# Two-layer graph network on one core: h rectified and split by groups of four tiles in the count stage, late padding cleared behind the next targets, variances in the key stage's last gap

## The chip, the cores and the metric

One NeuronCore of a Trainium2 chip. The metric is the device time of one launch in microseconds (us). The kernel before took 950.18 us, the median of 3 runs (948.94 to 950.89). One execution, with its own time, was also taken by the hardware profiler; it is the source of every row below.

## The reference, cut to what matters

```
src, dst = concat([_s, _d, loop]), concat([_d, _s, loop])     # 103125 edges over 3125 nodes
order = argsort(dst); src, dst = src[order], dst[order]       # edges sorted by target

h = relu(layernorm(x))                                        # x: 3125 x 64
agg  = segment_sum(h[src] + edge_attr, dst)                   # edge_attr: 103125 x 64
mean = agg / max(degree, 1)
g = relu(batchnorm(((1 + eps) * h + mean) @ W1 + b1))
x = x + relu(batchnorm(g @ W2 + b2))
h = relu(layernorm(x))
x = x + (three Chebyshev layers of K = 6 over the same edges, each with relu, plus h)
```

A Chebyshev layer multiplies by the scaled adjacency matrix five times. The kernel therefore builds the matrix of edge counts, 3125 x 3125 in f16, once in SBUF (tile `C`), and uses it for the segment sums too.

## The kernel before, in words

The 3125 nodes are G = 25 tiles of T = 125. The phases are blocks of five instruction streams (TensorE `pe`, VectorE `dve`, ScalarE `act`, GpSimd `pool`, SyncE `sp`), each in the order of the code; semaphores (`wait_ge`, `then_inc`) are all that orders one stream against another. Nothing else plans the work.

**Key stage (`keys_phase`).** It loads the edge lists, makes one key of target and source per edge, stores the keys, finds at which row of edges each target tile begins, and gathers the keys by five indirect DMAs on GpSimd (blocks j = 0 to NB - 1 = 4, tile `kw`, L288). For each block DVE splits the keys into digits (L435 to L440), TensorE turns them, and ACT copies them to `digits` (`copy_digits`, L268). `count` checks the digits, blocks 0 to 3 in one call and block 4 in another (L427, L428). Beside this the layer norm of x is prepared: DVE sums x, ACT makes the 25 squares (L343, semaphore `squared`), DVE reduces them to variances behind block 1 (L443, `var_a`), ACT takes the root (`layernorm_root`, L228, `std_a`), and DVE makes reciprocal and scaled mean at the end (`scales_made`). A phase ends when all streams are through.

**Count stage (`sorted_counts`).** For each target tile i of 125 nodes, in five groups g = 0 to 4 (NG = 5):
- DVE makes one-hot rows of the group's digits by one comparison (`group`, L688, tile `hot`, two slots), so it waits until TensorE has used the slot of two groups before (`groups_used`). Behind group 0 it turns the tile's target numbers `dk` into `rel` (`targets`, L701), behind groups 1 and 2 it makes the one-hot rows `oe` of the edge features' targets (`hots`, L710), and behind groups 2 to 4 it joins the sums of tile i - 2.
- TensorE multiplies the one-hot rows into counts (`group`, L757, 10 matmuls), and after group 3 the one-hot rows `oe` with the edge features `fx` (`features`, 88 matmuls, L770).
- ACT moves the counts of each group into `C` (`move_group`, L808).
- For the finished tile i - 1 TensorE, spread over the same groups in seven chunks of four tiles (NCH = 7, CHUNK = 4, the last of one tile; `chunks_at` gives chunk 0, chunk 1, chunks 2 and 3, chunk 4, chunks 5 and 6), multiplies `C` with `hs` to sum h over the edges (`sum_and_turn`, L510), and turns `C` by identity matmuls (L516) in two PSUM banks; ACT stores each turned chunk (`store_turned`, L536), and TensorE waits for the bank's store of two chunks before.
- SP loads the edge features of tile i + 2 as soon as TensorE has used those of tile i (`load_features`, L632, four DMAs), and GpSimd the target numbers of tile i + 2 as soon as DVE has made `rel` of tile i (`load_targets`, L623, four DMAs).

`hs` is h, scaled, as a sum of two f16 parts: ACT rectifies tile by tile (`relu_tiles`, L464, five tiles behind each group of tile 0), then `upper_parts` copies all 25 tiles to f16 in one instruction (L471); DVE subtracts for the lower part in one instruction (`lower_parts`, L479), which stands in its stream behind group 0 of tile 1. TensorE waits for it (`lower_made`) before group 0 of tile 1. h goes to DRAM as well (`store_h`, L486), in SP's stream behind the features of tile 1 and ahead of those of tile 2. x and h lie in the memory of `C`'s last four tiles (HELD = 4) until then, so the padding columns of these four are cleared (L674, semaphore `zeros_set`) only when `lower_made` and the store of h are through. In GpSimd's stream this clearing stands ahead of all target loads from tile 2 on. TensorE's loop over pairs of tiles asks for `zeros_set` = 2 at each pair's end.

`general_counts` is the other branch, for inputs whose edges don't fit the sorted plan; a flag chooses. It isn't taken here. The perceptron and Chebyshev phases follow and are the same in both kernels.

Of the kernel before, what the change touches and what calls it, by code (L numbers as in the profile page):

```python
# [22 lines left out]
ALU = mybir.AluOpType  # L23
# [208 lines left out]
def keys_phase(nc, s, b, A, sem, q, hw):  # L232
# [37 lines left out]
    with nc.Block() as block:  # L270
# [58 lines left out]
        @block.scalar  # L329
        def _(act):  # L330
            rows = A.dst[0:full * EPP].rearrange("(p c) -> p c", c=EPP)
            act.dma_start(b.dsti[0:LATE, :], rows[0:LATE, :]).then_inc(dsts_in, 16)
            act.wait_ge(pads_set, 2)
            act.dma_start(b.dsti[LATE:full, :], rows[LATE:, :]).then_inc(dsts_in, 16)
            tail = A.dst[full * EPP:E].rearrange("(p c) -> p c", p=1)
            act.dma_start(b.dsti[full:full + 1, 0:rest], tail).then_inc(dsts_in, 16)
            load_edges(act, A.src, b.srci, srcs_in)
            act.dma_start(tiles3(b.xa[:, :], D), A.x.rearrange("(i p) c -> p i c", p=T)).then_inc(x_in, 16)

            act.wait_ge(x_in, 16)  # L340
            act.wait_ge(mean_made, 1)
            for i in range(G):
                nc.scalar.activation(b.sqa[:, i * D:(i + 1) * D], b.xa[:, i * D:(i + 1) * D], ACT.Square,  # L343
                                     bias=b.sta[:, i:i + 1]).then_inc(squared, 1)
            layernorm_root(nc, act, s, b, b.sta, var_a, std_a)
            for j in range(NB):
                act.wait_ge(turned, j + 1)
                copy_digits(nc.scalar, j)

        @block.vector  # L350
        def _(dve):
# [79 lines left out]
            for j in range(NB):  # L431
                cols = slice(j * W, (j + 1) * W)
                kw, md, lod, m16, l16 = (t[0:T, cols] for t in (b.kw, b.md, b.lod, b.m16, b.l16))
                dve.wait_ge(gathered[j], 16)
                link(nc.vector.tensor_scalar(kw, kw, b.wkey0[0:T, j:j + 1], float(-T), ALU.subtract, ALU.max))  # L435
                link(nc.vector.tensor_scalar(md, kw, float(T * P), 1.0 / T, ALU.min, ALU.mult))
                nc.vector.tensor_scalar(m16, md, MAGIC, MAGIC, ALU.add, ALU.subtract).then_inc(digits_made, 1)
                dve.wait_ge(digits_made, 2 * j + 1)
                link(nc.vector.scalar_tensor_tensor(lod, m16, -float(T), kw, ALU.mult, ALU.add))
                nc.vector.tensor_scalar(l16, lod, float(T // 2), float(P), ALU.add, ALU.min).then_inc(digits_made, 1)  # L440
                if j == 1:
                    dve.wait_ge(squared, G)
                    nc.vector.tensor_reduce(var, tiles3(b.sqa[:, :], D), AX.X, ALU.add).then_inc(var_a, 1)  # L443
                if j == NB - 2:
                    count(0, NB - 1, 0)
            count(NB - 1, NB, 1)
            dve.wait_ge(std_a, 1)
            link(nc.vector.reciprocal(rstd, root))
# [16 lines left out]
                             scale=b.sta[:, 3 * s.G + i:3 * s.G + i + 1]).then_inc(hw.h_made, 1)  # L465


def upper_parts(nc, s, b, act, hw):

    act.wait_ge(hw.h_made, s.G)  # L470
    nc.scalar.activation(tiles3(b.hs[:, :], s.HW)[:, :, 0:s.D], tiles3(b.xca[:, :], s.D), ACT.Copy,  # L471
                         scale=HSCALE).then_inc(hw.upper_made, 1)


def lower_parts(nc, s, b, dve, hw):

    dve.wait_ge(hw.upper_made, 1)
    hs3 = tiles3(b.hs[:, :], s.HW)
    nc.vector.scalar_tensor_tensor(hs3[:, :, s.D:2 * s.D], tiles3(b.xca[:, :], s.D), HSCALE, hs3[:, :, 0:s.D], ALU.mult,  # L479
                                   ALU.subtract).then_inc(hw.lower_made, 1)  # L480


def store_h(s, b, sp, hw):
# [152 lines left out]
def sorted_counts(nc, s, b, A, q, w, hw):  # L636
# [11 lines left out]
        return (odd + g) % GSLOTS  # L648


    def by_pairs(engine, step):

        with engine.Fori(1, (G - 1) // 2) as pair:
            step(2 * pair, 0)
            step(2 * pair + 1, 1)
        step(G - 1, 0)
# [12 lines left out]

    def gpsimd(pool):  # L670
        nc.gpsimd.memset(block_pads(s, b, 0, G - HELD), 0.0).then_inc(q.zeros_set, 1)
        pool.wait_ge(hw.lower_made, 1)
        pool.wait_ge(hw.h_stored, 16)
        nc.gpsimd.memset(block_pads(s, b, G - HELD, G), 0.0).then_inc(q.zeros_set, 1)  # L674

        def load(i, odd):

            pool.wait_ge(q.rel_made, i + 1)
            load_targets(pool, s, b, A, i, odd, q)
        by_pairs(pool, load)  # L680

    def vector(dve):
        both_iotas = tiles3(b.iotas[:, :], 2).rearrange("p (t r) h -> p t r h", t=2)
# [30 lines left out]
        def tile(i, odd, pair, joins=True):  # L714
            for g in range(NG):
                group(i, odd, g)
                if g == 0 and not joins and odd:
                    lower_parts(nc, s, b, dve, hw)
                if g == 0:
                    targets(i, odd, pair)  # L720
                if g in (1, 2):
                    hots(i, g - 1)
                if joins and g == 2:
                    join_sums(nc, s, b, dve, i - 2, q)
                if joins and g == 3:
# [17 lines left out]
    def tensor(pe):  # L743
# [37 lines left out]
        def next_tile(j, odd, pair):  # L781

            for g in range(NG):
                group(j + 1, odd, g)
                for n in chunks_at(g, s.NCH):
                    sum_and_turn(nc, s, b, pe, j, n, q)
                if g == 3:
                    features(j + 1, odd, pair)
            if not odd:
                pe.wait_ge(q.zeros_set, 2)  # L790

        pe.wait_ge(hw.lower_made, 1)
        with pe.Fori(0, (G - 1) // 2) as pair:
            next_tile(2 * pair, 1, pair)
            next_tile(2 * pair + 1, 0, pair + 1)
        for n in range(s.NCH):
            sum_and_turn(nc, s, b, pe, G - 1, n, q)
        degrees(nc, s, b, range(FIRST_DEGREES))

    def scalar(act):  # L800
# [27 lines left out]
        start_counts(act, q)  # L828
        for g in range(NG):
            move_group(0, 0, g)  # L830
            relu_tiles(nc, s, b, act, hw, chunks_at(g, G))
        upper_parts(nc, s, b, act, hw)
        next_tile(0, 0)
        next_tile(1, 1)
        with act.Fori(1, (G - 3) // 2) as pair:
# [45 lines left out]
def general_counts(nc, s, b, A, q, ahead, w, hw):  # L881
# [35 lines left out]
    def gpsimd(pool):  # L917
        for landed in (ahead.dk_in0, ahead.dk_in1):
            pool.wait_ge(landed, 16 * len(FC))
        nc.gpsimd.memset(b.zeros[:, :], 0.0).then_inc(q.zeros_set, 1)  # L920
        pool.wait_ge(hw.lower_made, 1)
        pool.wait_ge(hw.h_stored, 16)
        nc.gpsimd.memset(block_pads(s, b, 0, G), 0.0).then_inc(q.zeros_set, 1)

    def vector(dve):
        lower_parts(nc, s, b, dve, hw)
        chain = Chain(dve, q.dve_own)
        first, iota = b.gen[:, 2:3], tiles3(b.iotas[:, 2 * P:], 2)[:, 0:T, 0]
        chain.link(nc.vector.memset(b.gen[:, :], 0.0))
# [31 lines left out]
    def tensor(pe):  # L961
# [32 lines left out]
            for n in range(s.NCH):  # L994
                sum_and_turn(nc, s, b, pe, i, n, q)
        pe.sem_inc(q.feats_used, 1)
        pe.wait_ge(hw.lower_made, 1)
        steps(pe, Step(add, before=open_tile, after=close_tile))
        degrees(nc, s, b, range(FIRST_DEGREES))

    def scalar(act):
        relu_tiles(nc, s, b, act, hw, range(G))
        upper_parts(nc, s, b, act, hw)
        start_counts(act, q)
        with act.Fori(0, G) as i:
            act.wait_ge(q.groups_used, i + 1)
# [682 lines left out]
```

## Time and profile before

| | |
|---|---|
| median of 3 runs | 950.18 us (948.94 to 950.89) |
| the profiled execution | 949.4 us, span 947.7 us |
| busy, share of the span | PE 848.4 us (90%), DVE 683.1 (72%), ACT 307.9 (32%), POOL 72.1 (8%) |
| granted TensorE clock, mean | 0.963 |
| edge feature loads | 100 DMAs, median 3.6 to 3.8 us to landing |

"Busy" is the time in which an engine executes; the span runs from the first to the last instruction. The key stage is the first 39 us of the span and the count stage the stretch from 39 to about 297 us. PE is TensorE's matmul, PEld its weight load, POOL is GpSimd, a q behind an engine's name is its queue of DMA or register instructions. L757 is line 757 of the kernel.

### The profile page before, as it was taken

The numbers are of one execution on the slowest core, as the hardware profiler recorded it, in microseconds if no ns is written. First come the engines' busy times: TensorE is split into PE (matmuls) and PEld (weight loads), VectorE is DVE, ScalarE is ACT, GpSimd is POOL, SyncE is SP. The second block draws the span as 40 slices with busy tenths as digits, with TensorE's granted clock in tenths as the row PEclk, the third lists the DMA queues.
The fourth block names the chain that finished last, engine by engine and source line by source line (L and its number), as shares of the span: only waits on it lengthen the run. The fifth ranks groups of instructions, "written<-read, shape, count | busy, mean of one in ns | idle before, by whom it ended". The sixth has DMA issues, their size and how long they took to land.

```text
span 947.7 us, 24324 instructions
## 1 busy us (share of the span) xinstructions
PE 848.4 (90%) x8837; PEld 534.8 (56%) x8837; DVE 683.1 (72%) x1624; ACT 307.9 (32%) x715; POOL 72.1 (8%) x139
## 2 busy tenths in 40 slices
PE   2367888888887889999999999999999999999997
PEld 1157777777777465455455554554555545555554
DVE  7859999999994476667667766666667666676664
ACT  1565767677675633111111122111101211111111
POOL 2212212122210200000000000000000000000000
PEclk9988999999999567999999999999999999999999
DMA  4443545454451300000000000000000000000001
GB/s 115 128 119 122 169 127 169 137 157 152 141 167 40 64 1 3 0 2 1 1 1 1 1 1 1 1 1 1 1 1 1 1 1 1 1 1 1 1 6 29
DMA packets 29861, 44.25 MB, mean 47 GB/s; under 512 B 15875, under 2 KB 16031, under 8 KB 29798
## 3 DMA queue, kind: packets, MB, share of 16 engines
q1 hardware_dynamic: 22200, 39.88, 13.3%
q0 software_dynamic: 4224, 1.90, 1.5%
q10 hardware_dynamic: 3374, 1.63, 0.7%
q8 instruction: 40, 0.66, 0.3%
q14 instruction: 23, 0.19, 0.1%
HBM read 41.26 MB, written 2.12 MB: 46 GB/s over the span
## 4 chain that ended last, share of the span: by engine, by line
PE 60%; DVE 1%; ACT 1%; issue 1%
PE ps L1338 52%; PE ps L1321 4%; PE ps L1356 3%; PE ps L1024 1%; DVE sum L1534 1%; ACT other L1457 0%; ACT hN L1444 0%; ACT bB L1444 0%; DVE ua L1594 0%; DVE ua L1572 0%; DVE hc L1597 0%; ACT hTp L1432 0%
## 5 line engine op out<-in xcount | busy, mean ns | idle before, releaser
L1338 PE MATMUL ps<-C,vs 125*128 125x500 f16 (+1 forms) x2625 | 515.8, 352 | 0.0
L1338 PEld LDWEIGHTS ps<-C,vs 125*128 125x128 f16 x2625 | 240.0, 98 | 239.1 <-issue 1.6
L1457 ACT ACTIVATE other<-ps 64x250 f32<-64x250 f32 (+1 forms) x195 | 71.4, 366 | 428.5 <-PE ps L1338 427.4
L688 DVE TENSOR_TENSOR hot<-digits,iotas 128x2560 f16<-128x2560 f16 x125 | 185.0, 1482 | 8.8 <-PE ps L757 7.1
L1534 DVE TENSOR_TENSOR sum<-ps,other 64x250 f32<-64x250 f32 (+1 forms) x195 | 78.9, 405 | 124.7 <-ACT other L1457 122.8
L757 PE MATMUL ps<-hot 128*128 128x125 f16 x1250 | 98.5, 225 | 36.6 <-DVE hot L688 29.4
L808 ACT ACTIVATE C<-ps 125x625 f32 (+1 forms) x125 | 89.9, 719 | 66.4 <-PE ps L757 65.0
L757 PEld LDWEIGHTS ps<-hot 128*128 128x128 f16 x1250 | 78.8, 100 | 49.2 <-issue 24.5
L536 ACT ACTIVATE C<-ps 125x500 f32 (+3 forms) x175 | 88.7, 540 | 16.6 <-PE ps L516 16.2
L510 PE MATMUL ps<-hs,C 125*128 125x129 f16 x625 | 71.3, 225 | 15.3 <-ACT stageh L543 15.3
L1572 DVE TENSOR_TENSOR ua<-ps,gv 125x256 f32<-125x256 f32 (+1 forms) x105 | 41.2, 392 | 36.5 <-PE ps L1356 36.1
L623 POOL DMA_DIRECT2D dk<-in_dst_dram x100 | 53.6, 537 | 160.9 <-issue 160.9
L516 PE MATMUL ps<-ident,C 125*128 125x125 f16 x625 | 61.8, 222 | 0.2
L510 PEld LDWEIGHTS ps<-hs,C 125*128 (+1 forms) x625 | 47.1, 99 | 21.2 <-issue 18.0
L1356 PE MATMUL ps<-identf,sum 128*125 128x128 f32 (+1 forms) x210 | 45.0, 296 | 2.8 <-ACT bB L1444 1.2
L1291 POOL PARTITION_ALL_REDUCE mx<-mx x15 | 5.3, 355 | 543.2 <-DVE mx L1563 543.2
L1552 DVE TENSOR_TENSOR vs<-ua,vs 125x256 f16<-125x256 f32 (+1 forms) x105 | 41.7, 397 | 3.6
L710 DVE TENSOR_TENSOR oe<-rel,iotas 128x704 f32<-128x704 f32 x50 | 44.2, 884 | 0.0
L1321 PE MATMUL ps<-Vt,hTp 64*125 64x128 f32 x450 | 43.9, 304 | 0.1
L1356 PEld LDWEIGHTS ps<-identf,sum 128*125 128x125 f32 (+1 forms) x210 | 34.0, 187 | 16.6 <-issue 4.1
L1321 PEld LDWEIGHTS ps<-Vt,hTp 64*125 64x125 f32 x450 | 31.6, 190 | 19.1 <-issue 16.4
L516 PEld LDWEIGHTS ps<-ident,C 125*128 (+1 forms) x625 | 41.3, 99 | 1.7 <-ACT C L536 0.6
(188 smaller groups left out, 618.7 us busy)
## 6 DMA issues: line engine op xcount, KB each, us to landing
fx<-in_edge_attr_dram SPq DMA_DIRECT2D x50, 352.0 KB, 3.6
fx<-in_edge_attr_dram SPq DMA_DIRECT2D x25, 384.0 KB, 3.8
fx<-in_edge_attr_dram SPq DMA_DIRECT2D x25, 320.0 KB, 3.6
dk<-in_dst_dram POOLq DMA_DIRECT2D x50, 5.5 KB, 3.3
xa<-in_x_dram ACTq DMA_DIRECT2D x1, 781.2 KB
h_dram<-xca SPq DMA_DIRECT2D x1, 781.2 KB
hin<-h_dram SPq DMA_DIRECT2D x1, 781.2 KB
hc<-in_x_dram SPq DMA_DIRECT2D x1, 781.2 KB
```

What stands on the lines that cost most here:

```text
L510: nc.tensor.matmul(b.ps[0:P, SUMS * BANK:SUMS * BANK + s.HW], b.C[:, ds(i * s.NP + k * T, P)], b.hs[:, k * s.HW:(k + 1) * s.HW], start=(k ...
L516: last = nc.tensor.matmul(b.ps[0:P, at:at + T], b.C[:, ds(i * s.NP + k * T, P)], b.ident16[0:T, 0:T], start=True, stop=True)
L536: nc.scalar.activation(b.C[:, ds(i * s.NP + k0 * T, kn * T)], b.ps[0:T, at:at + kn * T], ACT.Copy).then_inc(q.c_stored, 1)
L623: sp.dma_start(dk[:, FAT[j]:FAT[j] + n], A.dst[ds(first, P * n)].rearrange("(p c) -> p c", p=P)).then_inc(landed, 16)
L688: return nc.vector.tensor_tensor(nc_to, digit.unsqueeze(3).broadcast_to([P, blocks, 2, P, HALF]), both_iotas.unsqueeze(1).broadcast_to([P, ...
L757: last = nc.tensor.matmul(b.ps[0:P, at:at + M], o_l[:, :, h], o_m[:, :, h], start=(h == 0), stop=(h == HALF - 1))
L808: nc.scalar.activation(to, counts, ACT.Copy).then_inc(q.bt_made, 1)
L1321: last = nc.tensor.matmul(ps[0:T, at:at + 2 * D], b.hTp[rows, tile * T:(tile + 1) * T], b.Vt[rows, weights:weights + 2 * D], start=True, s ...
L1338: last = nc.tensor.matmul(ps[:, at:at + kn * T], source[:, k * 2 * D:(k + 1) * 2 * D], b.C[:, k * s.NP + k0 * T:k * s.NP + (k0 + kn) * T], ...
L1356: last = nc.tensor.matmul(to, total[n % 2][0:rows, k * T:(k + 1) * T], b.identf[0:rows, 0:rows], start=True, stop=True, is_transpose=(rows ...
L1457: last = nc.scalar.activation(other[n % 2][to_row:to_row + D, 0:w], ps[row:row + D, at + k * T:at + k * T + w], ACT.Copy)
L1534: last = nc.vector.tensor_tensor(total[n % 2][row:row + D, 0:w], ps[row:row + D, at + k * T:at + k * T + w], other[n % 2][row:row + D, 0:w ...
```

## The change

In the key stage the reduction to variances moves from behind block 1 to behind block 3 (NB - 2), the check of blocks 0 to 3 moves from there to behind block 4, and ACT takes the root ahead of block 4's digits instead of ahead of all digits. In the count stage `upper_parts` and `lower_parts` work on one chunk of four tiles. ACT rectifies and splits chunks 0 to 4 behind the five groups of tile 0, and chunks 5 and 6 behind the first two moves of tile 1. DVE makes the lower parts behind the groups of tile 1, and TensorE waits for each chunk's lower part at its sum: the wait stands in the half of the loop body for odd tiles, so it is met in every pair. GpSimd loads the target numbers of tiles 2 and 3 before it clears the late padding, and TensorE's loop is cut in two, with the one wait for `zeros_set` = 2 between the halves.

```diff
@@ keys_phase, ACT
-            layernorm_root(nc, act, s, b, b.sta, var_a, std_a)
             for j in range(NB):
+                if j == NB - 1:
+                    layernorm_root(nc, act, s, b, b.sta, var_a, std_a)
                 act.wait_ge(turned, j + 1)
                 copy_digits(nc.scalar, j)
@@ keys_phase, DVE, in the loop over the blocks j
-                if j == 1:
+                if j == NB - 2:
                     dve.wait_ge(squared, G)
                     nc.vector.tensor_reduce(var, tiles3(b.sqa[:, :], D), AX.X, ALU.add).then_inc(var_a, 1)
-                if j == NB - 2:
-                    count(0, NB - 1, 0)
+            count(0, NB - 1, 0)
             count(NB - 1, NB, 1)
@@
-def upper_parts(nc, s, b, act, hw):
-    act.wait_ge(hw.h_made, s.G)
-    nc.scalar.activation(tiles3(b.hs[:, :], s.HW)[:, :, 0:s.D], tiles3(b.xca[:, :], s.D), ACT.Copy,
+def upper_parts(nc, s, b, act, hw, n):
+    k0, kn = s.chunks[n]
+    relu_tiles(nc, s, b, act, hw, range(k0, k0 + kn))
+    act.wait_ge(hw.h_made, k0 + kn)
+    nc.scalar.activation(tiles3(b.hs[:, :], s.HW)[:, k0:k0 + kn, 0:s.D], tiles3(b.xca[:, :], s.D)[:, k0:k0 + kn], ACT.Copy,
                          scale=HSCALE).then_inc(hw.upper_made, 1)
-def lower_parts(nc, s, b, dve, hw):
-    dve.wait_ge(hw.upper_made, 1)
-    hs3 = tiles3(b.hs[:, :], s.HW)
+def lower_parts(nc, s, b, dve, hw, n):
+    k0, kn = s.chunks[n]
+    dve.wait_ge(hw.upper_made, n + 1)
+    hs3 = tiles3(b.hs[:, :], s.HW)[:, k0:k0 + kn]
...
@@ sorted_counts, GpSimd
         nc.gpsimd.memset(block_pads(s, b, 0, G - HELD), 0.0).then_inc(q.zeros_set, 1)
-        pool.wait_ge(hw.lower_made, 1)
+        load(2, 0)
+        load(3, 1)
+        pool.wait_ge(hw.lower_made, s.NCH)
         pool.wait_ge(hw.h_stored, 16)
         nc.gpsimd.memset(block_pads(s, b, G - HELD, G), 0.0).then_inc(q.zeros_set, 1)
...
-        by_pairs(pool, load)
+        by_pairs(pool, load, 2)
@@ sorted_counts, DVE, behind each group of tile 1
-                if g == 0 and not joins and odd:
-                    lower_parts(nc, s, b, dve, hw)
+                if not joins and odd:
+                    for n in chunks_at(g, s.NCH):
+                        lower_parts(nc, s, b, dve, hw, n)
@@ sorted_counts, TensorE
                 for n in chunks_at(g, s.NCH):
+                    if odd:
+                        pe.wait_ge(hw.lower_made, n + 1)
                     sum_and_turn(nc, s, b, pe, j, n, q)
...
-            if not odd:
-                pe.wait_ge(q.zeros_set, 2)
-
-        pe.wait_ge(hw.lower_made, 1)
-        with pe.Fori(0, (G - 1) // 2) as pair:
+        def two_tiles(pair):
             next_tile(2 * pair, 1, pair)
             next_tile(2 * pair + 1, 0, pair + 1)
+        with pe.Fori(0, (G - 1) // 4) as pair:
+            two_tiles(pair)
+        pe.wait_ge(q.zeros_set, 2)
+        with pe.Fori((G - 1) // 4, (G - 1) // 2) as pair:
+            two_tiles(pair)
@@ sorted_counts, ACT
                 move_group(j + 1, 1 - odd, g)
+                if isinstance(j, int) and j == 0 and NG + g < s.NCH:
+                    upper_parts(nc, s, b, act, hw, NG + g)
...
             move_group(0, 0, g)
-            relu_tiles(nc, s, b, act, hw, chunks_at(g, G))
-        upper_parts(nc, s, b, act, hw)
+            upper_parts(nc, s, b, act, hw, g)
```

`general_counts` gets the same calls, chunk by chunk.

## Rows read from the trace of the kernel before

**Rows 1.** Windows: stretch, length; busy us of each engine (instructions); granted clock, DMA share, GB/s.
```profile
50.00:52.00 2.00, 1.99 (x42) 1.65 (x30) 0.00 (x0) 1.40 (x5) 0.00 (x0) 1.00 0.00 0
...
56.00:58.00 2.00, 0.00 (x0) 0.00 (x0) 2.00 (x3) 0.00 (x0) 0.00 (x0) 0.50 0.45 144
...
101.70:111.50 9.80, 8.47 (x193) 7.44 (x191) 9.44 (x13) 6.83 (x14) 2.14 (x4) 1.00 0.48 150
```
**Rows 2.** Timeline of DVE, count stage: start, us, instruction, count [idle before, releaser].
```profile
39.43 1.49 DVE L688 TENSOR_TENSOR hot<-digits,iotas 128x2560 f16<-128x2560 f16 x1 [1.75 <-PEq L744]
...
42.42 0.88 DVE L710 TENSOR_TENSOR oe<-rel,iotas 128x704 f32<-128x704 f32 x1
...
45.42 4.37 DVE L688 TENSOR_TENSOR hot<-digits,iotas 128x2560 f16<-128x2560 f16 x3
56.00 1.83 DVE L479 SCALAR_TENSOR_TENSOR hs<-xca,hs 125x1600 f16<-125x1600 f32 x1 [6.20 <-ACT hs L471]
...
71.99 0.26 DVE L701 SCALAR_TENSOR_TENSOR rel<-dk,tfirst,goff 128x44 f32<-128x44 int32 x1 [5.38 <-DMA dk<-in_dst_dram]
...
82.39 1.49 DVE L688 TENSOR_TENSOR hot<-digits,iotas 128x2560 f16<-128x2560 f16 x1 [0.73 <-PE ps L757]
...
92.14 1.49 DVE L688 TENSOR_TENSOR hot<-digits,iotas 128x2560 f16<-128x2560 f16 x1 [0.32 <-PE ps L757]
```
**Rows 3.** Timeline of ACT, tile 0 of the count stage.
```profile
42.32 0.72 ACT L808 ACTIVATE C<-ps 125x625 f16<-125x625 f32 x1 [5.03 <-PE ps L757]
...
52.03 0.71 ACT L808 ACTIVATE C<-ps 125x625 f16<-125x625 f32 x1 [0.63 <-PE ps L757]
52.63 1.75 ACT L464 ACTIVATE xca<-xa,sta 125x64 f32<-125x64 f32 x5
54.41 1.55 ACT L471 ACTIVATE hs<-xca 125x1600 f16<-125x1600 f32 x1
```
**Rows 4.** Timeline of TensorE, count stage.
```profile
50.91 1.08 PE L757 MATMUL ps<-hot 128*128 128x125 f16 x10
58.23 1.21 PE L757 MATMUL ps<-hot 128*128 128x125 f16 x10 [6.23 <-DVE hs L479]
...
62.55 0.40 PE L510 MATMUL ps<-hs,C 125*128 125x129 f16 x4
62.79 0.38 PE L516 MATMUL ps<-ident,C 125*128 125x125 f16 x4
...
89.76 1.54 PE L770 MATMUL ps<-fx,oe 128*32 128x64 f32 x88
```
**Rows 5.** Timeline of GpSimd: the clearing of the late padding.
```profile
63.56 0.12 POOL L674 MEMSET C<- 125x12 f16 x1 [24.53 <-DMA h_dram<-xca]
```
**Rows 6.** Timeline of SP's queue: the store of h.
```profile
54.41 0.34 SPq L486 DMA_DIRECT2D h_dram<-xca  x1
```
**Rows 7.** Tile fx from 56 to 57.5 and 62 to 64: ns, starts; us to landing.
```profile
L632 SPq DMA_DIRECT2D fx<-in_edge_attr_dram x1: 345/345/345, 56.7 to 56.7; - x1
...
L632 SPq DMA_DIRECT2D fx<-in_edge_attr_dram x1: 333/333/333, 63.2 to 63.2; - x1
...
DMA to landing us min/median/max: 4.5/4.5/4.5
```
**Rows 8.** Timeline of DVE, key stage: variances, blocks 2 and 3, the last.
```profile
27.34 1.82 DVE L443 TENSOR_REDUCE sta<-sqa 125x25 f32<-125x1600 f32 x1 [2.26 <-ACT sqa L343]
29.08 0.34 DVE L435 TENSOR_SCALAR kw<-kw,wkey 125x256 f32<-125x256 f32 x1
...
30.78 0.34 DVE L435 TENSOR_SCALAR kw<-kw,wkey 125x256 f32<-125x256 f32 x1
...
37.53 0.15 DVE L454 TENSOR_TENSOR flag<-flagf 1x1 int32<-1x1 f32 x1
```
**Rows 9.** Tile kw, gathers of blocks 2, 3 and 4, in that order.
```profile
L288 POOL DMA_INDIRECT kw<-key_dram,rowidx x3: 1207/1207/1212, 20.0 to 23.0; - x3
...
DMA to landing us min/median/max: 4.9/6.3/7.3
```

More of the change, by code:

```diff
@@ L465, in relu_tiles @@
                              scale=b.sta[:, 3 * s.G + i:3 * s.G + i + 1]).then_inc(hw.h_made, 1)
-def upper_parts(nc, s, b, act, hw):
-    act.wait_ge(hw.h_made, s.G)
-    nc.scalar.activation(tiles3(b.hs[:, :], s.HW)[:, :, 0:s.D], tiles3(b.xca[:, :], s.D), ACT.Copy,
-                         scale=HSCALE).then_inc(hw.upper_made, 1)
-def lower_parts(nc, s, b, dve, hw):
-    dve.wait_ge(hw.upper_made, 1)
-    hs3 = tiles3(b.hs[:, :], s.HW)
-    nc.vector.scalar_tensor_tensor(hs3[:, :, s.D:2 * s.D], tiles3(b.xca[:, :], s.D), HSCALE, hs3[:, :, 0:s.D], ALU.mult,
-                                   ALU.subtract).then_inc(hw.lower_made, 1)
+def upper_parts(nc, s, b, act, hw, n):
[3 more added lines that the diff above has]
+    nc.scalar.activation(tiles3(b.hs[:, :], s.HW)[:, k0:k0 + kn, 0:s.D], tiles3(b.xca[:, :], s.D)[:, k0:k0 + kn], ACT.Copy,
+                         scale=HSCALE).then_inc(hw.upper_made, 1)
+def lower_parts(nc, s, b, dve, hw, n):
+    k0, kn = s.chunks[n]
+    dve.wait_ge(hw.upper_made, n + 1)
+    hs3 = tiles3(b.hs[:, :], s.HW)[:, k0:k0 + kn]
+    nc.vector.scalar_tensor_tensor(hs3[:, :, s.D:2 * s.D], tiles3(b.xca[:, :], s.D)[:, k0:k0 + kn], HSCALE, hs3[:, :, 0:s.D],
+                                   ALU.mult, ALU.subtract).then_inc(hw.lower_made, 1)
 def store_h(s, b, sp, hw):
@@ L648, in slot_of, with by_pairs @@
         return (odd + g) % GSLOTS
-    def by_pairs(engine, step):
-        with engine.Fori(1, (G - 1) // 2) as pair:
+    def by_pairs(engine, step, first=1):
+        with engine.Fori(first, (G - 1) // 2) as pair:
             step(2 * pair, 0)
@@ L671, in gpsimd @@
         nc.gpsimd.memset(block_pads(s, b, 0, G - HELD), 0.0).then_inc(q.zeros_set, 1)
-        pool.wait_ge(hw.lower_made, 1)
-        pool.wait_ge(hw.h_stored, 16)
-        nc.gpsimd.memset(block_pads(s, b, G - HELD, G), 0.0).then_inc(q.zeros_set, 1)
         def load(i, odd):
@@ L679, in load @@
             load_targets(pool, s, b, A, i, odd, q)
-        by_pairs(pool, load)
+        load(2, 0)
+        load(3, 1)
+        pool.wait_ge(hw.lower_made, s.NCH)
+        pool.wait_ge(hw.h_stored, 16)
+        nc.gpsimd.memset(block_pads(s, b, G - HELD, G), 0.0).then_inc(q.zeros_set, 1)
+        by_pairs(pool, load, 2)
     def vector(dve):
@@ L920, in gpsimd @@
         nc.gpsimd.memset(b.zeros[:, :], 0.0).then_inc(q.zeros_set, 1)
-        pool.wait_ge(hw.lower_made, 1)
+        pool.wait_ge(hw.lower_made, s.NCH)
         pool.wait_ge(hw.h_stored, 16)
@@ L925, in vector @@
     def vector(dve):
-        lower_parts(nc, s, b, dve, hw)
+        for n in range(s.NCH):
+            lower_parts(nc, s, b, dve, hw, n)
         chain = Chain(dve, q.dve_own)
@@ L996, in tensor @@
         pe.sem_inc(q.feats_used, 1)
-        pe.wait_ge(hw.lower_made, 1)
+        pe.wait_ge(hw.lower_made, s.NCH)
         steps(pe, Step(add, before=open_tile, after=close_tile))
@@ L1001, in scalar @@
     def scalar(act):
-        relu_tiles(nc, s, b, act, hw, range(G))
-        upper_parts(nc, s, b, act, hw)
+        for n in range(s.NCH):
+            upper_parts(nc, s, b, act, hw, n)
         start_counts(act, q)
```

## The prediction

> **What bounds the kernel now.** I read the busy time by stretch first, then each engine's instructions in order of time around the two places that the edits touch, and last the landing times of the transfers there. In a settled stretch of the count stage DVE is busy 9.44 of 9.80 us and TensorE 8.47 of 9.80 at full clock [rows 1]. So DVE paces this stage, and one tile costs what lies between two equal points of it: 92.14 - 82.39 = 9.75 us, of which it waits about 0.3 us for TensorE's last group of the tile before [rows 2]. What can be won is therefore DVE's standing time. There are two long stops before that rhythm starts. At 56.00 DVE has stood 6.20 us for ACT's `hs`, and the row of that ACT instruction explains why: all 25 rectified tiles come first (the last five at 52.63), then one 1.55 us copy at 54.41 [rows 2, 3]. TensorE stands 6.23 us for DVE's half of it [rows 4]. At 71.99 DVE has stood 5.38 us for the target numbers `dk` of tile 2, which GpSimd could issue only after its memset at 63.56, for which it had waited 24.53 us on the store of h [rows 2, 5]. In the key stage DVE stands 2.26 us for the squares [rows 8]. Everything after the counts follows in a chain and is not touched, so what is won by tile 3 stays won unless something new is late.
>
> **Count stage, before any shift from the key stage.** All times here are on the old time line; I build the new one from old durations.
> - ACT. A group's move takes 0.60 us (52.03 to 52.63), a rectified tile 1.75/5 = 0.35 [rows 3]. The 256-column piece of the scaled copy isn't in the trace: pro rata it is 1.55 x 256/1600 = 0.25 us, and on the line from 0.35 us at 64 columns to 1.55 at 1600 it is 0.50. I take 0.40, nearer to that line because it has a fixed part. A turn is 0.60 + 4 x 0.35 + 0.40 = 2.40 us. Four of them from 42.32 end at 51.92, just ahead of the fifth move, which waits for TensorE until 52.03 as before [rows 3]. So the chunks stand ready at 44.7, 47.1, 49.5, 51.9 and 54.4. Then come the move of tile 1's first group (55.0), chunk 5 (56.8), one stored block of 500 columns where a move writes 625 (at most 0.60; 0.55, so 57.4), the next move (58.0) and tile 24 (58.3). All of h is there 3.9 us later than before (54.41 [rows 3]); the sums don't see that, the store does.
> - DVE. Its three comparisons from 45.42 end at 49.79; chunk 0 is ready by then. A 256-column piece of the lower part is 1.83 x 256/1600 = 0.29 us pro rata and at most 0.55 with a whole small instruction (0.26) as fixed cost; I take 0.36 [rows 2]. The next comparison waits for TensorE's last group of tile 0 (50.91 + 1.08 = 52.0 [rows 4]), and starts at 52.15. With 1.44 us from comparison to comparison ((4.37 - 1.49)/2) and 0.80 for half of the one-hots [rows 2], tile 1 runs 52.15, 54.75, 57.7, 59.5 and, after seven pieces in all, the first comparison of tile 2 ends at 62.9. With the 0.2 of the targets DVE stands at 63.1 before the second comparison of tile 2. TensorE's last group of tile 1 ends at 62.7 by the same count, with a wait of 0.7 us for ACT's second stored block at 59.0, so DVE is just the later one.
> - GpSimd. The targets of tile 2 now wait only for the targets of tile 0 (before 42) and land before 50, those of tile 3 before 60. The 5.38 us stop goes. In its place the loads of tile 4 wait for the store: it took 54.41 to 63.56 [rows 5, 6], so 58.3 + 9.15 = 67.5; from the memset to DVE's use it was 71.99 - 63.56 = 8.4 us, so 76, against a need at 63 + 2 x 9.75 = 82.5. Hidden by 6 us. The pads of the last tiles are waited for once, twelve tiles on. Hidden.
> - So the same comparison that stood at 72.25 (71.99 + 0.26 [rows 2]) comes at 63.1, and the next tile's, 82.39 before, could come at 63.1 + 9.75 = 72.8: 9.6 us earlier.
> - What is late next: SP. It holds the edge features of tile 2 behind the store of h. In the trace the store is issued at 54.41, and the first of these four loads is issued at 56.7, the last at 63.2, and that lands 4.5 us later, 67.7: 13.3 us after the store [rows 6, 7]. The store now starts at 58.3, so they land at 71.6. TensorE takes them 89.76 - 82.39 = 7.37 us after that second comparison [rows 2, 4], so it would want them at 63.1 + 7.4 = 70.5. It waits 1.1 us, and DVE, which has 0.3 us per tile to spare at most and waits for the group behind them, gets all of it. I cost the count stage at 9.6 - 1.1 = 8.5 us.
> - TensorE's loop. In 12 of the 24 turns it waits seven times for a semaphore long reached. A sum of four and the turn behind it, which has such a wait between, lie 62.79 - 62.55 = 0.24 us apart, against 4 x 129 columns at 2.4 GHz = 0.215 [rows 4]: 0.025 us. One in seven lies on the chain to DVE: 12 x 0.025 = 0.3 us. If all 84 did, 2.1 us. The cut of the loop in two happens once; no such boundary is in the trace. The nearest is the 1.75 us at the stage's entry [rows 2], and the least is nothing; I take 0.1.
>
> **The splitting rule.** The row says what one whole instruction costs, 1.55 us for 1600 columns on ACT and 1.83 on DVE [rows 2, 3]; no row has a piece. The Trainium skill (VectorE: DVE Perf Modes, "The TRN2 errata — SBUF-src ops pay a fixed extra latency per instruction") speaks against this edit: many small tiles pay a fixed cost each, and it gives 224 cycles + columns at 1.2 GHz on ScalarE and 58 + columns at 0.96 GHz on VectorE. By it, as an estimate, a piece is 0.40 and 0.33 us, the whole 1.52 and 1.73, which this trace bears out to 6%; the splitting then costs 1.1 us on ACT and 0.5 on DVE, and the sum stays as it is.
>
> **Key stage.** DVE reached its wait at 25.08 (27.34 - 2.26). Now it goes on with block 2, 1.70 us (29.08 to 30.78), to 26.8 [rows 8]. Its keys, asked for at 20.0, land 4.9 us later, in time; block 3's, asked for at 21.5, after 6.3, at 27.8 [rows 9]: a new wait of 1.0 us. Block 3 ends at 29.5, the variance's 1.74 us at 31.3, after the last gather (23.0 + 7.3 = 30.3 [rows 9]). From here all work is as before. Of 2.26 us standing time 1.0 comes back: DVE's last instruction here, 37.53, comes 1.2 us earlier. The root is made behind block 3's digits on ACT, 0.3 us and a table load after the variance, by about 33, and DVE asks for it at 35.5; a second table load would be hidden too. TensorE's and ACT's last digits are done by 34. The count of all four blocks only changes places with block 4.
>
> **Sum.** 1.2 + 8.5 - 0.3 - 0.1 = 9.3 us. The profiled execution took 949.4 us (span 947.7 and 1.7 around it), so 940.1; it lies 0.8 below the median of 950.18, so the median should come to 940.9. Forecast 940.7.
>
> **Rivals.**
> - A. The features are no limit. If the loads keep nearer the pitch that undisturbed ones have, or ACT finishes h sooner (a piece at 0.25 saves about 0.3), the 1.1 us isn't lost: 10.4 us, 939.8. For it: the stop is only 1.1 us by a sum of many terms. Against: the four loads were spread over 6.5 us behind the store.
> - B. The store takes more. In the trace the loads ran beside the store for its last 6.9 us (56.7 to 63.56) and landed 4.1 us behind it (67.7). If they move only once it has landed, at 67.5, they need between 4.1 and the whole 11.0 us; at the middle, 7.5, TensorE waits until 75.0, 4.5 us instead of 1.1. Then 5.9 us are won, 944.3. For it: both go through one queue. Against: the store's 9.15 us would then be its own, and nothing in the rows says so.
> - C. TensorE stays at 1.2 GHz through tile 1. The granted clock is 1.00 in 50 to 52, and 0.50 after DVE's stop (56 to 58); ten matmuls take 1.21 us at the low level and 1.08 at 50.91 [rows 1, 4]. Without the stop of 6.23 us there should be no fall, but the new order has gaps of 1.3 us. At the low level the features cost twice their 1.54 us [rows 4] and the last sums and the group 0.6 more, so the comparison at 63.1 comes at about 65.2; the feature loads then hide, and 9.6 - 2.1 = 7.5 us are left: 941.7. This isn't far from the forecast, since the two delays lie side by side.
> - D. Slower than before. Each added wait breaks the loading of TensorE's weights ahead of its matmuls, in the sum of all 84. To eat 9.6 us it must cost 0.11 us a time, all on the path; then the time is 950.3, and 952.5 at 0.14. Against: the wait that is in the rows costs 0.025.
> - E. The change doesn't do what it says: something else than the store holds GpSimd, so the loads of tile 2's targets stay behind it. Then they follow the later store: 67.5 + 8.4 = 75.9 against 71.99, so 3.9 us are lost and 1.2 won, 953. Against: the idle before the memset names the store, and the loads now stand ahead of that wait.
>
> **Chances.** The forecast and its near ends (C with it) 0.60, A 0.20, B or E 0.14, D and all unknown loss 0.06. The unknown prices move the forecast by 0.5 us up and down (ACT's piece at 0.50 puts the store 0.5 us later), the loop by up to 1.8. The clock of the stages behind the counts rises at its own times and the shown runs span 1.95 us. The range that takes in A and most of B is 937.5 to 944.8. What differs from no change by under 0.2% (1.9 us) can't be told from it by a measurement of this kernel: faster 0.93, same 0.04, slower 0.03.
>
> **What would show it.** The page after should have DVE's stop for `hs` gone, with a stop of about 2 us for TensorE before tile 1's second comparison; no stop at all for `dk`; 1 us for block 3's gather; the store issued near 57 (58.3 - 1.2); TensorE idle about 1 us ahead of tile 2's features, released by their DMA; and 9.75 us a tile from there on. If the tile's period grows, the added waits cost more than I say. If DVE's idle ahead of tile 1 stays at 6 us, the chunks are late, and the first step is wrong.

## The result, and the profile after

The changed kernel took 943.65 us (median of 4, 941.40 to 945.39) beside 949.72 for the kernel before on the same chip: ratio 0.9928, 95% interval 0.9913 to 0.9943. The forecast of 940.7 was 2.95 us too low, inside its range. The profiled execution is the fastest of the four: 941.4 us, span 939.7, against 949.4 and 947.7 before. The count stage of the kernel before, said above to end at about 297, has DVE's last instruction at 303.13.

DVE, timeline of the changed kernel (columns as in [rows 2]): every instruction from block 2 of the keys to tile 3 ahead of which it stood, with its last of the key stage (36.88) and the first lower part (49.06).
```profile
25.94 0.35 DVE L436 TENSOR_SCALAR kw<-kw,wkey 125x256 f32<-125x256 f32 x1 [1.24 <-DMA kw<-key_dram,rowidx]
28.40 0.35 DVE L436 TENSOR_SCALAR kw<-kw,wkey 125x256 f32<-125x256 f32 x1 [0.66 <-DMA kw<-key_dram,rowidx]
...
36.88 0.15 DVE L454 TENSOR_TENSOR flag<-flagf 1x1 int32<-1x1 f32 x1
38.78 1.49 DVE L694 TENSOR_TENSOR hot<-digits,iotas 128x2560 f16<-128x2560 f16 x1 [1.75 <-PEq L751]
...
49.06 0.42 DVE L483 SCALAR_TENSOR_TENSOR hs<-xca,hs 125x256 f16<-125x256 f32 x1
...
51.53 1.49 DVE L694 TENSOR_TENSOR hot<-digits,iotas 128x2560 f16<-128x2560 f16 x1 [1.88 <-PE ps L764]
...
62.44 1.49 DVE L694 TENSOR_TENSOR hot<-digits,iotas 128x2560 f16<-128x2560 f16 x1 [0.22 <-PE ps L764]
...
73.45 1.49 DVE L694 TENSOR_TENSOR hot<-digits,iotas 128x2560 f16<-128x2560 f16 x1 [1.58 <-PE ps L764]
```
The stops of 6.20 and 5.38 us in [rows 2] are gone. The comparison that stood at 82.39 stands at 73.45, 8.9 us earlier. The 2.26 us for the squares [rows 8] turned into 1.24 and 0.66 for two gathers. The new stop of 1.58 us comes from TensorE; the timelines of TensorE, of SP's queue and of GpSimd:
```profile
71.09 1.54 PE L777 MATMUL ps<-fx,oe 128*32 128x64 f32 x88 [1.22 <-DMA fx<-in_edge_attr_dram]
...
57.78 0.34 SPq L490 DMA_DIRECT2D h_dram<-xca  x1
...
66.95 0.12 POOL L685 MEMSET C<- 125x12 f16 x1 [12.19 <-DMA h_dram<-xca]
```
The store starts 3.4 us later than in [rows 6], and TensorE waits 1.22 us for the edge features that lie behind it. The clearing is late by the same 3.4 us [rows 5], and nobody waits for it.

From tile 3 to the end of the counts the two kernels keep their distance; then a part is given back. DVE's last instruction of the count stage and its first of the next, kernel before:
```profile
303.13 0.26 DVE L576 TENSOR_SCALAR agg<-stagef,rdeg 125x64 f32<-125x64 f32 x1
308.95 0.15 DVE L1190 TENSOR_SCALAR ep<-ep 125x1 f32<-125x1 f32 x1 [5.57 <-PEq L859]
```
The same two, changed kernel:
```profile
294.16 0.26 DVE L580 TENSOR_SCALAR agg<-stagef,rdeg 125x64 f32<-125x64 f32 x1
301.37 0.15 DVE L1205 TENSOR_SCALAR ep<-ep 125x1 f32<-125x1 f32 x1 [6.96 <-PEq L873]
```
303.13 - 294.16 = 8.97 us earlier; 308.95 - 301.37 = 7.58. The exit of the stage takes 7.21 instead of 5.82 us, released by TensorE's queue. This wasn't in the forecast.

### The profile page after: what moved, and what is told of

Same layout as the page of the kernel before. It is cut to its first block, busy times and chain, and to the rows that moved or that the text cites. A ratio compares the mean times of both kernels' runs of the same rounds, so it can differ in the third digit from the quotient of the medians.

```text
span 939.7 us, 24325 instructions
## 1 busy us (share of the span) xinstructions
PE 845.7 (90%) x8837; PEld 530.8 (56%) x8837; DVE 683.5 (73%) x1630; ACT 308.2 (33%) x721; POOL 72.3 (8%) x139
## 3 DMA queue, kind: packets, MB, share of 16 engines
q1 hardware_dynamic: 22200, 39.88, 13.3%
## 4 chain that ended last, share of the span: by engine, by line
PE 60%; DVE 1%; issue 1%; ACT 1%; DVEq 0%; ACTq 0%
PE ps L1353 52%; PE ps L1336 4%; PE ps L1371 3%; PE ps L1039 1%; DVE sum L1549 1%; ACT other L1472 0%; DVE hc L1626 0%; ACT hN L1459 0%; ACT bB L1459 0%; DVE ua L1609 0%; DVE ua L1587 0%; DVE hc L1612 0%; DVE degs L1622 0%; DVE growth L1625 0%; DVE degs L1623 0%
## 5 line engine op out<-in xcount | busy, mean ns | idle before, releaser
L764 PE MATMUL ps<-hot 128*128 128x125 f16 x1250 | 95.9, 223 | 28.5 <-DVE hot L694 26.9
L1587 DVE TENSOR_TENSOR ua<-ps,gv 125x256 f32<-125x256 f32 (+1 forms) x105 | 41.2, 392 | 36.5 <-PE ps L1371 36.0
```

The costliest lines, as they stand in the source:

```text
L764: last = nc.tensor.matmul(b.ps[0:P, at:at + M], o_l[:, :, h], o_m[:, :, h], start=(h == 0), stop=(h == HALF - 1))
```

## The experiments

Each is an edit of the changed kernel unless said otherwise, with 4 to 5 timed executions (before_cut 11). The ratio is to the kernel before measured beside it, whose median was 949.72, 951.22 (again to parts_whole), 950.14 (one_loop to key_gaps) or 950.42 us (the last four), so compare ratios and not medians between these groups. Times in us; "tile 3" is the start of DVE's second comparison of tile 3, "end" its last instruction of the count stage, "exit" the time from there to its first of the next stage, "later" from that to its maximum `mx` of the first Chebyshev step, about 70 us on.

| kernel | median | ratio, 95% interval | tile 3 | end | exit | later | span |
|---|---|---|---|---|---|---|---|
| before (profile) | 949.4 | 1 | 82.39 | 303.13 | 5.82 | 70.91 | 947.7 |
| changed (profile) | 943.65 | 0.9928, 0.9913 to 0.9943 | 73.45 | 294.16 | 7.21 | 70.49 | 939.7 |
| again | 942.53 | 0.9923, 0.9909 to 0.9938 | 74.87 | 295.61 | 6.71 | 70.52 | 940.9 |
| key_as_before | 943.59 | 0.9920, 0.9906 to 0.9933 | 75.08 | 295.82 | 6.92 | 72.80 | 943.4 |
| targets_behind_store | 954.26 | 1.0038, 1.0024 to 1.0052 | 84.77 | 305.52 | 6.98 | 70.48 | 950.8 |
| parts_whole | 946.45 | 0.9951, 0.9937 to 0.9965 | 76.98 | 297.73 | 6.87 | 72.16 | 944.8 |
| one_loop | 942.52 | 0.9915, 0.9900 to 0.9930 | 74.45 | 295.21 | 5.83 | 72.78 | 941.7 |
| before_cut | 952.31 | 1.0019, 1.0010 to 1.0028 | 82.33 | 303.12 | 7.22 | 72.27 | 950.5 |
| features_first | 942.71 | 0.9918, 0.9905 to 0.9932 | 73.13 | 293.92 | 7.10 | 72.33 | 941.4 |
| key_gaps | 941.62 | 0.9915, 0.9902 to 0.9929 | 71.53 | 292.28 | 6.66 | 72.79 | 939.6 |
| h_first | 939.30 | 0.9887, 0.9867 to 0.9907 | 72.59 | 293.32 | 6.90 | 68.86 | 936.9 |
| h_and_features_first | 939.97 | 0.9891, 0.9872 to 0.9911 | 72.12 | 292.83 | 6.64 | 72.44 | 939.8 |
| three_edits | 939.34 | 0.9876, 0.9859 to 0.9894 | 71.63 | 292.33 | 5.78 | 72.61 | 938.6 |
| four_edits | 938.91 | 0.9883, 0.9866 to 0.9899 | 69.56 | 290.35 | 5.79 | 72.71 | 936.7 |

From `mx` to the end all profiles agree, 567.8 to 568.1 us. "Later" varies from 68.9 to 72.8 with no relation to the edit but with TensorE's mean granted clock in that stretch: 0.64 to 0.65 in the five profiles with 68.9 to 70.9 us, 0.61 to 0.62 in the nine with 72.2 to 72.8. So spans of these kernels have 2 us or more of scatter that isn't the edit's, and medians probably too. The columns ahead of it are the ones to compare.

**again**: no edit. 

> The changed kernel once more, beside the kernel before on this chip. Theory 1 (the stops add up): in the one profile DVE stood at tile 3 8.9 us earlier than before, the exit of the count stage gave 1.4 back, and the stages behind it moved by the clock's phase; so 6.5 to 8.5 us less than before in the median, DVE's stops again 1.9 us (gathers), 1.9 us (TensorE, tile 1) and none for the targets, TensorE 1.2 us for the features of tile 2, and again about 1.4 us more than before between the last DVE instruction of the count stage and the first of the next. Rival (the later stages decide): the exit's 1.4 us is chance and comes out at 5.6 us as before; then the median gain is 8 us or more in some runs and 6 in others.

The gain came again (8.7 us by the medians, 942.53 against 951.22), and the exit again took longer than 5.8. But the way was another. Windows of this profile (columns as in [rows 1]):
```profile
58.00:60.00 2.00, 1.11 (x10) 0.98 (x11) 2.00 (x3) 1.97 (x6) 0.00 (x0) 0.71 0.18 54
60.00:62.00 2.00, 2.00 (x35) 1.81 (x37) 2.00 (x4) 1.78 (x4) 0.00 (x0) 0.50 0.48 147
62.00:64.00 2.00, 2.00 (x92) 1.91 (x85) 0.74 (x2) 0.21 (x1) 0.00 (x0) 0.94 0.81 253
```
TensorE fell to 1.2 GHz in tile 1, between short waits, and DVE and TensorE were late:
```profile
64.22 1.49 DVE L694 TENSOR_TENSOR hot<-digits,iotas 128x2560 f16<-128x2560 f16 x1 [1.49 <-PE ps L764]
...
71.69 1.31 PE L777 MATMUL ps<-fx,oe 128*32 128x64 f32 x76
73.56 0.50 PE L777 MATMUL ps<-fx,oe 128*32 128x64 f32 x12 [0.56 <-issue]
```
This is rival C of the prediction, and as it said the features then don't hold TensorE. What it didn't say: 76 of their 88 matmuls in, TensorE stood 0.56 us with nothing to wait for that the profile names ("issue"). h_first below has its cause.

**key_as_before**: the three key stage edits undone. 

> The change with the key stage left as it was (variances behind block 1, count behind block 3, root ahead of all digits). Theory 1: DVE's last key instruction back at 37.5 instead of 36.9, all else shifted, 0.7 us slower than the changed kernel, 6 us faster than before. Rival (the key edit is worth its 2.26 us of old standing time): 2.2 us slower than the changed kernel. Second rival (it is worth nothing, since the gathers' landing varies by more): equal to it within 0.3 us, and the waits for the gathers differ between runs.

```diff
-                if j == NB - 1:
-                    layernorm_root(nc, act, s, b, b.sta, var_a, std_a)
...
-                if j == NB - 2:
+                if j == 1:
...
+                if j == NB - 2:
+                    count(0, NB - 1, 0)
```
Not decided by the time: x itself landed 1.4 us late in its profile (`sta` at 19.21 against 17.8). From there to the stage's last instruction it took 19.72 us, as before (19.71), the change 19.24 in one profile and 19.71 in the other, and 18.84 to 19.71 in all eight with this edit. It is worth 0 to 0.9 us after x, far from 2.26; the stage's end lay at 36.5 to 37.4 in these eight profiles, against 37.53 before.

**targets_behind_store**: GpSimd's order as before. 

> The change, but GpSimd's target loads of tiles 2 and 3 stand behind the clearing of the late padding again. Theory 1 (the store holds them, and h is finished later now): the clearing at 67, the targets of tile 2 at 75.4 against 71.99 before, so a stop of about 13 us on DVE, tile 3 some 3 us later than before, and in all 3 to 5 us slower than before (953 to 955). Rival (the loads were late for another reason, for instance their own issue): the stop stays near 5.4 us, and the time is 3 to 4 us better than before.

```diff
-        load(2, 0)
-        load(3, 1)
         pool.wait_ge(hw.lower_made, s.NCH)
...
-        by_pairs(pool, load, 2)
+        by_pairs(pool, load)
```
```profile
74.80 0.27 DVE L705 SCALAR_TENSOR_TENSOR rel<-dk,tfirst,goff 128x44 f32<-128x44 int32 x1 [13.71 <-DMA dk<-in_dst_dram]
...
66.44 0.12 POOL L683 MEMSET C<- 125x12 f16 x1 [28.15 <-DMA h_dram<-xca]
```
As Theory 1 had it: 13.7 us, and the kernel is 3.0 us slower than before (951.22), 2.4 us of it at tile 3 and 1.2 at the exit. Without the targets ahead the rest of the change is a loss, since the chunks finish h later and this order hangs the next targets on it.

**parts_whole**: one instruction for each part. 

> The change, but h's two parts are each made by one instruction for all 25 tiles as before (ACT rectifies five tiles behind each group); targets ahead, key stage and cut loop as in the change. Theory 1: DVE stands 6.2 us for hs again, not for the targets; the second comparison of tile 2 comes 4.8 us earlier than before, plus 0.7 from the key stage, less 1.4 at the exit: 4 us faster than before, 946. The store is issued at 53.8, so TensorE doesn't wait for features. Rival (one stop hides the other: without chunks the targets alone give little): the time is within 1.5 us of before.

```diff
-            upper_parts(nc, s, b, act, hw, g)
+            relu_tiles(nc, s, b, act, hw, chunks_at(g, G))
+        upper_whole(nc, s, b, act, hw)
...
+        pe.wait_ge(hw.lower_made, s.NCH)
```
DVE stood 6.49 us for `hs` again, not for targets. 946.45 against 951.22 before and 942.53 for the change measured beside it: without chunks the rest of the change gives 4.8 us, and the chunks add 3.9 by the medians, but 2.7 by the ratios and 2.1 (beside "again") to 3.5 us at tile 3.

**one_loop**: TensorE's loop uncut. 

> The change with TensorE's loop in one piece; the wait for the late padding is met at each pair's end, as before. In four profiles of kernels with the cut loop the next stage began 6.7 to 7.2 us after the count stage's last DVE instruction, against 5.8 in the kernel before. Theory 1 (the cut makes TensorE's program longer, and leaving it takes 0.9 to 1.4 us more): back to 5.8 us, and 1 us faster than the change. The first wait comes at 73.8, after the clearing at 67, so it costs nothing. Rival (the exit's 1 us comes from the added waits and calls, or is chance): 6.7 to 7.2 us as in the change, and the same time.

```diff
-        with pe.Fori(0, (G - 1) // 4) as pair:
+        with pe.Fori(0, (G - 1) // 2) as pair:
             two_tiles(pair)
-        pe.wait_ge(q.zeros_set, 2)
-        with pe.Fori((G - 1) // 4, (G - 1) // 2) as pair:
-            two_tiles(pair)
+            pe.wait_ge(q.zeros_set, 2)
```
**before_cut**: the kernel before with the loop cut and nothing else. 

> The kernel before with nothing but TensorE's loop cut in two, the wait for the late padding between the halves. Theory 1 (cutting lengthens the program, the exit pays): 6.7 to 7.2 us at the exit instead of 5.8, 0.9 to 1.4 us slower than before, 951 to 952. Rival: the same as before within 0.3 us, exit 5.8.

The two exits (DVE's first instruction of the next stage), one_loop and before_cut:
```profile
301.04 0.15 DVE L1203 TENSOR_SCALAR ep<-ep 125x1 f32<-125x1 f32 x1 [5.57 <-PEq L871]
```
```profile
310.34 0.15 DVE L1194 TENSOR_SCALAR ep<-ep 125x1 f32<-125x1 f32 x1 [6.97 <-PEq L863]
```
This is shown from both sides: exit 5.83 with one loop, 7.22 with two, and before_cut is slower than before by 0.19% (0.10 to 0.28). What takes longer stands in the traces too: instructions are fetched as packets of 16 KB on a DMA queue of their own, q8. Packets, MB and share of the 16 engines, before and before_cut:
```profile
q8 instruction: 40, 0.66, 0.3%
```
```profile
q8 instruction: 44, 0.72, 0.3%
```
These two kernels differ in TensorE's program alone, so I take q8 for TensorE's. It has 40 packets in all four kernels with one copy of the loop body and 44 in all ten with two. Late in the exit there is one packet with one copy (one_loop: at 298.16, 1.07 us long) and there are two, nearly together, with two copies, the second 1.9 to 2.3 us long (before_cut: at 306.00, 2.00). In all fourteen profiles DVE's next stage begins 1.8 to 2.3 us after the last of them ends.

The cut is a pure loss, 0.8 to 1.4 us by the exits; the wait that it saves costs nothing to be seen, since the clearing is done some seven us before the first pair ends. The medians of one_loop and "again" don't show it: in the one_loop profile TensorE's clock fell in tile 1 as in "again", and "later" was 2.3 us longer.

**features_first**: SP loads tile 2's features ahead of the store. 

> The change with SP's loads of tile 2's edge features ahead of the store of h, not behind it. Theory 1 (TensorE's 1.2 us stop in tile 2 is the price of the store in front): loads issued from 50, landed before 56, no stop; tile 3 begins 1.2 us earlier than in the change in runs with TensorE at full clock in tile 1, and in runs in which the clock falls there, nothing is gained, since TensorE is late anyway: median 0.6 to 1.2 us faster than the change. The store is issued at the same time and lands sooner, about 5 us after, so the clearing comes at about 63. Rival (the loads are slow on their own): the stop stays near 1 us.

```diff
+        load(2, 0)
         store_h(s, b, sp, hw)
-        by_pairs(sp, load)
+        load(3, 1)
+        by_pairs(sp, load, 2)
```
TensorE's matmuls of these features, and a window ahead of the stop (last three numbers: clock, DMA share, GB/s):
```profile
69.47 1.31 PE L779 MATMUL ps<-fx,oe 128*32 128x64 f32 x76
71.80 0.49 PE L779 MATMUL ps<-fx,oe 128*32 128x64 f32 x12 [1.01 <-issue]
```
```profile
66.00:68.00 2.00, 1.72 (x26) 1.49 (x26) 2.00 (x4) 1.93 (x6) 0.53 (x1) 1.00 0.89 329
```
The wait for the DMA is gone, as Theory 1 had it, but 1.0 us of it comes back as a stop for issue at the 77th matmul. Tile 3 begins 0.3 us earlier, and the medians don't differ. The DMA stop was real and hid another.

**h_first** and **h_and_features_first**: ACT rectifies five tiles a group and splits four; the second has the features first as well. 

> The change with ACT rectifying five tiles behind each group of tile 0, as before, and splitting the chunk of four after them; chunks 5 and 6 are only split behind the first moves of tile 1. Theory 1 (the late end of h makes the features late): h is complete at about 54.8 instead of 57.8, the features of tile 2 land 3 us sooner, TensorE doesn't wait for their DMA; ACT's fifth move comes 0.9 us later, which no engine waits for but TensorE's first sum (0.7 us). What is won is at most 1.2 us, and less where TensorE has another stop there: in the runs in which features of tile 2 had landed, it stood 0.4 to 1.0 us in the middle of them for nothing but the issue of its instructions. Theory 2 (instruction fetch is the limit behind the features): 0 to 0.6 us faster than the change. Rival: the later moves cost more than they bring, 0.5 us slower.

> The same with SP's loads of tile 2's features ahead of the store as well. Theory 2 (TensorE's instructions come by DMA, and in the first pass through its loop they are late while the store and the next features fill the queues: 1.0 us in the kernel with the features first): the store now ends before 60 and the features of tile 3 before 68, so the queues are freer and the stop for issue shrinks to under 0.5 us; tile 3 begins 0.7 us or more earlier than with the features alone first. Rival (the stop comes from TensorE running into the end of what was fetched, whatever the queues do): it stays at 1 us.

```diff
             move_group(0, 0, g)
+            relu_tiles(nc, s, b, act, hw, chunks_at(g, G))
             upper_parts(nc, s, b, act, hw, g)
```
TensorE in h_first, and in h_and_features_first:
```profile
69.49 1.31 PE L776 MATMUL ps<-fx,oe 128*32 128x64 f32 x76
71.27 0.50 PE L776 MATMUL ps<-fx,oe 128*32 128x64 f32 x12 [0.47 <-issue]
```
```profile
69.55 1.74 PE L778 MATMUL ps<-fx,oe 128*32 128x64 f32 x88
```
The store goes out at 54.43 instead of 57.78. The stop for issue shrinks from 1.01 to 0.47 and, with both edits, to 0.2 at most (1.74 us for the 88 matmuls, against 1.54 undisturbed), always at the same place in the program. Tile 3 begins 0.9 and 1.3 us earlier than in the change. By the ratios both kernels are some 3 us faster than the change, more than these starts explain; no profile places the rest.

The traces show what TensorE waited for. In the four profiles with this stop the 77th matmul starts 1.28 to 1.44 us after the end of a 16 KB packet of q8 (features_first: packet 69.40 to 70.36, matmul 71.80), in h_and_features_first 1.29 us after one that ended at 69.50, and in none of the fourteen does it start sooner. So the stop is a wait for instructions, as Theory 2 has it, but its reason for their being late isn't borne out. With both edits the store ended at about 65 and not before 60 (the clearing is at 65.10, in features_first at 65.87), and the DMA share in 66 to 68 was 0.98 against 0.89, yet the stop went. The 0.47 of h_first also lies between the 0.42 of one_loop and the 0.56 of "again", whose stores ended later. What decides when the packet comes stays open.

**key_gaps**: blocks 0 and 1 checked behind block 1, variances behind block 2, the rest checked last. 

> The change with the key stage's work laid into the gaps that its gathers leave: blocks 0 and 1 are checked behind block 1, the variances come behind block 2, blocks 2 to 4 are checked last. DVE stood 1.2 to 1.4 us for block 2's gather and 0.4 to 1.1 for block 3's. Theory 1: the check of two blocks (1.0 us) fills the first wait, the variances (1.75) the second; DVE's last key instruction comes 1.5 us earlier than in the change, about 35.5, and so does all else. Rival (the gathers of blocks 3 and 4 land so late that a new wait takes the place): less than 0.5 us.

```diff
+                if j == 1:
+                    count(0, 2, 0)
-                if j == NB - 2:
+                if j == 2:
                     dve.wait_ge(squared, G)
...
-            count(0, NB - 1, 0)
-            count(NB - 1, NB, 1)
+            count(2, NB, 1)
```
```profile
26.16 0.35 DVE L436 TENSOR_SCALAR kw<-kw,wkey 125x256 f32<-125x256 f32 x1
...
27.87 1.81 DVE L446 TENSOR_REDUCE sta<-sqa 125x25 f32<-125x1600 f32 x1
29.60 0.35 DVE L436 TENSOR_SCALAR kw<-kw,wkey 125x256 f32<-125x256 f32 x1
...
35.34 0.15 DVE L455 TENSOR_TENSOR flag<-flagf 1x1 int32<-1x1 f32 x1
```
No stop is left between block 0 and the end; 35.34 against 36.88. This is what the key stage's edit could have brought with the gathers' landing read right and the checks laid into the gaps too. Tile 3 begins 1.9 us earlier than in the change; by time (0.9915, 0.9902 to 0.9929) the two can't be told apart.

**three_edits** (one_loop, key_gaps, features_first) and **four_edits** (h_first as well). 

> The change with one loop, the key stage's gaps filled, and the features of tile 2 ahead of the store. The single results add up: exit 1.1 to 1.4 us less, key stage 1.5 us less, features 0.3 to 0.6 less: 3 us less than the change, 939 to 940, ratio to before 0.989. Rival (each only uncovers the next stop): not under 941.

> The same three and ACT's order with h complete first. Theory 2: another 0.5 us, 939, the fastest of all. Rival: no faster than the three edits, since TensorE's issue stop or its clock in tile 1 decides.

Both beat the change, 0.9876 and 0.9883 of before, and can't be told by time from each other or from h_first alone (0.9887); in its profile four_edits is 2.1 us ahead at tile 3, where three_edits had TensorE at the low clock (granted 0.50 in 58 to 60). Its first stop after tile 1's is DVE's usual 0.30 us:
```profile
49.19 1.49 DVE L696 TENSOR_TENSOR hot<-digits,iotas 128x2560 f16<-128x2560 f16 x1 [1.22 <-PE ps L766]
...
69.56 1.49 DVE L696 TENSOR_TENSOR hot<-digits,iotas 128x2560 f16<-128x2560 f16 x1 [0.30 <-PE ps L766]
```

## Why the prediction was right, and where it was off

- **Chunks.** Right. Pieces were forecast at 0.40 (ACT) and 0.36 us (DVE); they last 0.42 and 0.42, with 0.33 and 0.34 from start to start. In the changed kernel the second comparison of tile 1 waits 1.88 us for TensorE, as expected. (The prediction's 0.5 us for the splitting on DVE should be 0.36 by the numbers that it gives; nothing hangs on it.)
- **Targets ahead.** Right, stop for `dk` gone; shown by undoing it. The rival "the change doesn't do what it says" gave 953 for that undone state, measured 954.26.
- **Features behind the store.** Right in mechanism and size: 13.3 us from store to last landing carried over (57.78 to 66.5 + 4.5 = 71.0), stop 1.22 against 1.1. Rival A (no such stop) is out for this profile; rival B isn't borne out. The forecast took this stop for the only one there. With the loads ahead (features_first) a stop for instructions of 1.0 us took its place; in the changed kernel itself that packet had ended at 69.56, early enough, so what this one would have lost without its DMA wait is not known.
- **Low clock in tile 1 (C).** It happens in some executions: "again", one_loop and three_edits, three of the eleven profiles with chunks. In "again" tile 3 stood 0.9 us later after correction for the key stage, against 1.0 forecast. That is partly luck: the low clock cost less at tile 2 than the 2.1 us forecast (1.3), and the stop for instructions, 0.56, wasn't in the sum. Gaps of 1.3 us, which the prediction named as what might bring it, stood in both executions of the changed kernel (1.26 and 1.33 us), and the clock fell in one of them.
- **Key stage.** Mechanism right, size off: 0.65 and 0.14 us earlier instead of 1.2. The prediction took the gathers' landing from the trace of before (4.9, 6.3, 7.3 us [rows 9]); in the change they took 5.8, 6.7 and 7.3, so block 2 had a wait of its own.
- **Added waits in TensorE's loop.** Forecast 0.3 us; measured nothing: 8.94 us of distance at tile 3, 8.97 at the end of the counts. Rival D (0.11 us a time) is out.
- **The cut loop.** The step that failed, as the prediction put it: "The cut of the loop in two happens once; ... I take 0.1." It costs 0.8 to 1.4 us, not at the boundary (0.33 us idle "issue" at 181.6, where DVE was the pace) but at the exit, where all engines wait for TensorE's queue. The prediction's upper bound, 1.75 us from the stage's entry, held. The Trainium skill (Runtime: NRT & Kernel Launch, "Instruction fetch mechanics") says that a sequencer refills its instructions in blocks of 16 KiB by its own DMA and that a taken branch out of what it holds stalls on such a fetch. The traces agree with the 16 KB and the queue of its own. The runs show the size and that the cut does it, and the profiles show one more such packet late in the exit, taking about 1 us longer, with the next stage beginning 1.8 to 2.3 us behind the last. That a taken branch is what calls for it no run shows.
- **Sum for the profile**: forecast 940.1, measured 941.4: the loss at the exit was put 1.3 too low, the key stage's gain 0.55 and the count stage's 0.2 too high, the waits 0.3 too high, and "later" gave 0.4 back. So the close agreement, 1.3 us in 9, is a sum of errors of both signs. The prediction's own sum gives 940.9 for the median, and it wrote 940.7. The median lies 2.3 us above its own fastest, profiled run. "Later" is 70.5 us in that one and up to 72.8 in profiles of the other kernels, so the median may hold 1 to 2 us of it; no profile of its other executions shows it.

## What to carry to other kernels

When work is split so that it starts sooner, look for who needs the whole: here all of h came 3.4 us later, and the store, what is queued behind it on SP, and what waits for it on GpSimd moved with it. Moving only the targets out of that line turned a loss of 0.4% into a gain of 0.7%. A wait inside a loop was free; a second copy of the loop body wasn't: it brought four more fetches of instructions, one of them where all engines wait. A stop that is named by its releaser may cover another of nearly its size, so a forecast for taking it away should ask what is next in the same place.

## What the runs showed of the hardware that was not expected

- Leaving a stage took 5.8 us from DVE's last to its next instruction with one copy of TensorE's loop body (four profiles) and 6.6 to 7.2 with two (ten profiles).
- In four kernels TensorE stood 0.4 to 1.0 us for issue at the 77th of the 88 matmuls of tile 2 (in none of them did it wait for the features' DMA). It went on 1.3 to 1.4 us after the end of a 16 KB packet of instructions. Where that packet had ended 1.5 us or more ahead of the matmul, there was no stop.
- With TensorE waiting some 0.9 to 1.3 us at a time, the granted clock stayed at 1.00 in one execution of the changed kernel and fell to 0.50 from 59 to 62 in another.
- TensorE began tile 0 at 1.2 GHz in all fourteen profiles (ten matmuls took 1.21 us, later 0.74), though the windows print a clock of 1.00 there. The first record of the clock in the changed kernel's trace is at 52.02, so ahead of it the matmuls alone tell. In features_first the clock rose at 49.20, and DVE's wait in tile 1 was 0.89 instead of 1.88 us. So the 1.00 in 50 to 52 of [rows 1] isn't tile 0's clock. The 88 matmuls of tile 0 and of tile 1 in the changed kernel:
```profile
47.54 2.78 PE L777 MATMUL ps<-fx,oe 128*32 128x64 f32 x88
...
60.08 1.54 PE L777 MATMUL ps<-fx,oe 128*32 128x64 f32 x88
```
